# New order of step 0, of the weight work and its loads, and of the last ten steps in an attention and feed-forward layer

## The edit

Four things move; no arithmetic is added or left out.

- Step 0 and what stands just ahead of it: the last key projections are taken in two halves each, with a unit of the search behind each half, and step 0 has no search unit woven into its scores. VectorE takes the four units of that stretch in an order that fits.
- WORK has a new order. The value bias goes from step 3 to step 45 (with its GpSimd addition, which stood at the start of block 1), low from 5 to 39, the first size from 7 to 4 and the first transpose (w1) from 11 to 7; the zeroing of three tiles becomes a piece of its own at step 18; the last w2 goes from 55 to 51.
- Loads: the first three loads of w_fc, issued at step 3 before, are issued between the stores and the placing of the last key slice; the six late loads (output weight and bias, low-rank parts, gate), which stood there, are issued behind that placing.
- From the step at which the search has ended (54), TensorE does the four score banks of a step first and then all eight value products of the step before it.

```diff
@@ -333,12 +333,12 @@
         table.lend(("v", 7))
 
 
-        WORK = ((3, "value_bias", 0), (5, "low", 0), (7, "size", 0), (9, "size", 1), (11, "w1", 0), (12, "size", 2),
-                (13, "w1", 1), (15, "size", 3), (17, "w1", 2), (19, "size", 4), (20, "w1", 3), (21, "size", 5),
-                (23, "w1", 4), (24, "size", 6), (27, "w1", 5), (28, "size", 7), (29, "w1", 6), (31, "w1", 7),
-                (32, "u", 0), (33, "half_size", 0), (35, "half_size", 1), (39, "w2", 0), (41, "w2", 1),
-                (43, "half_size", 2), (44, "ut", 0), (45, "half_size", 3), (47, "ut", 1), (49, "scale", 0),
-                (51, "w2", 2), (55, "w2", 3))
+        WORK = ((4, "size", 0), (5, "size", 1), (7, "w1", 0), (9, "size", 2), (11, "w1", 1), (12, "size", 3),
+                (15, "w1", 2), (17, "size", 4), (18, "zeros", 0), (19, "w1", 3), (20, "size", 5), (21, "size", 6),
+                (23, "w1", 4), (25, "size", 7), (27, "w1", 5), (28, "w1", 6), (29, "w1", 7), (30, "u", 0),
+                (31, "half_size", 0), (33, "half_size", 1), (35, "ut", 0), (36, "ut", 1), (37, "w2", 0),
+                (39, "low", 0), (41, "w2", 1), (43, "half_size", 2), (44, "half_size", 3), (45, "value_bias", 0),
+                (47, "scale", 0), (49, "w2", 2), (51, "w2", 3))
 
         def weight_uses(what, n):
             return {"value_bias": [("vo",)], "low": [("low",)], "w1": [("w1", n)], "ut": [("ut", n)],
@@ -509,16 +509,17 @@
                                    stop=(k == KC - 1))
                 ins.then_inc(s_projected, 1)
 
-            def other_keys(s, t):
+            def other_keys(s, t, half=None):
                 first, end, _, _ = TILES[t]
-                i, bank = lend(("rk", s, t))
+                i, bank = lend(("rk", s, t)) if half in (None, 0) else (USE["rk", s, t][0], banks[USE["rk", s, t][0]])
                 if s == 0 and t == 0:
                     e.wait_ge(s_const_k, 16)
-                for k in range(KC):
+                for k in range(KC) if half is None else (half,):
                     convolved(s, k)
                     ins = e.matmul(bank[0:end - first, :], kw[:, k, first:end], xd[:, s, k, :], start=(k == 0),
                                    stop=(k == KC - 1))
-                ins.then_inc(s_filled[i], 1)
+                    if k == KC - 1:
+                        ins.then_inc(s_filled[i], 1)
 
             def values_of(pair):
                 i, bank = lend(("v", pair))
@@ -838,23 +839,29 @@
             values_of(6)
             done = max_scores(done, 36)
             place_max(0)
-            other_keys(3, 0)
+            for k in range(KC):
+                other_keys(3, 0, k)
+                done = max_scores(done, done + 2)
             for step, (b, j) in enumerate(STEP):
                 at, end = (2 * goal[step] if step else done), 2 * goal[step + 1]
                 for gp in range(GP):
-                    if at < end:
+                    if at < end and step:
                         score_and_search(step, gp, at)
                         at += 2
                     else:
                         score_pair(step, gp)
                     if step == 0 and gp == 0:
-                        other_keys(3, 1)
-                        at = max_scores(at, at + 2)
+                        for k in range(KC):
+                            other_keys(3, 1, k)
+                            at = max_scores(at, at + 2)
                         values_of(7)
                     if gp == GP - 1:
                         max_scores(at, end)
-                    if step > 0:
+                    if 0 < step < SEARCH_END:
                         times_v(step - 1, gp)
+                if step >= SEARCH_END:
+                    for i in range(2):
+                        times_v(step - 1, i)
                 if j == BLOCK_STEPS[b] - LEAD + 1 and b + 1 < NB:
                     place_max(b + 1)
                 if j == 2 and b > 0:
@@ -1182,12 +1189,14 @@
             reduce_max(14, 16)
             combine_max(0)
             split_max(0)
-            reduce_max(16, 19)
+            reduce_max(16, 20)
             lower_keys(3, 0)
-            reduce_max(19, 20)
+            reduce_max(20, 21)
             lower_keys(3, 1)
+            reduce_max(21, 22)
             for step, (b, j) in enumerate(STEP):
-                reduce_max(goal[step], goal[step + 1])
+                if step:
+                    reduce_max(goal[step], goal[step + 1])
                 if j == BLOCK_STEPS[b] - LEAD and b + 1 < NB:
                     combine_max(b + 1)
                     split_max(b + 1)
@@ -1583,12 +1592,19 @@
 
             def weights(what, n):
                 if what == "low":
-
-                    j, k = USE["low",]
-                    e.wait_ge(s_filled[j], k + 1)
+                    split_low()
+                elif what == "zeros":
+
+                    for s in range(2):
+                        e.wait_ge(s_kout[s], STORES * 16)
                     for zeros in (u_turned, *y3):
                         e.memset(zeros[:, :].bitcast(F32), 0.0).then_inc(s_low_zero, 1)
-                    split_low()
+                elif what == "value_bias":
+                    i, k = USE["vo",]
+                    e.wait_ge(s_emptied[i], k + 1)
+                    e.wait_ge(s_own_norm, TT)
+                    e.tensor_tensor(own[:, :, :], own[:, :, :], ob_all[:, :].unsqueeze(1).broadcast_to([P, TT, C]),
+                                    ALU.add).then_inc(s_biased, 1)
                 elif what == "size":
                     scales_of_fc(n)
                     ternary_of_fc(n)
@@ -1634,13 +1650,6 @@
             for step, (b, j) in enumerate(STEP):
                 if j == 2 and b > 0:
                     divide_sums(b - 1)
-                if step == BEGIN[1]:
-
-                    i, k = USE["vo",]
-                    e.wait_ge(s_emptied[i], k + 1)
-                    e.wait_ge(s_own_norm, TT)
-                    e.tensor_tensor(own[:, :, :], own[:, :, :], ob_all[:, :].unsqueeze(1).broadcast_to([P, TT, C]),
-                                    ALU.add).then_inc(s_biased, 1)
                 if step in weights_at:
                     weights(*weights_at[step])
                 if step in tail_at and tail_at[step] == "project":
@@ -1724,10 +1733,7 @@
                 e.dma_start(proj_rows, w_proj[c * P:(c + 1) * P, :]).then_inc(s_wrow[c], 16)
 
             def weights(what, n):
-                if what == "value_bias":
-                    for f in range(AHEAD):
-                        load_fc(f)
-                elif what == "w1":
+                if what == "w1":
                     load_fc(n + AHEAD)
                     if n == FT - 1:
                         load_proj(0)
@@ -1770,13 +1776,15 @@
             for s in range(NSC):
                 store_keys(s)
                 if s == NSC - 1:
-
-                    for dst, src in ((ob_all[:, :], row_of_all(o_b).broadcast_to([P, C])),
-                                     (ow[:, :, :], contraction(o_wT)), (fbT[:, :], fast_bT), (vlr[:, :], v_lr),
-                                     (u_all[:, :, :], u_rows.rearrange("p (f r) -> p f r", r=R)),
-                                     (gate_all[:, :], row_of_all(gate).broadcast_to([P, 1]))):
-                        e.dma_start(dst, src).then_inc(s_late, 16)
+                    for f in range(AHEAD):
+                        load_fc(f)
                 place_keys(s)
+
+            for dst, src in ((ob_all[:, :], row_of_all(o_b).broadcast_to([P, C])),
+                             (ow[:, :, :], contraction(o_wT)), (fbT[:, :], fast_bT), (vlr[:, :], v_lr),
+                             (u_all[:, :, :], u_rows.rearrange("p (f r) -> p f r", r=R)),
+                             (gate_all[:, :], row_of_all(gate).broadcast_to([P, 1]))):
+                e.dma_start(dst, src).then_inc(s_late, 16)
             for step, (b, j) in enumerate(STEP):
                 if j == BLOCK_STEPS[b] - LEAD + 1 and b + 1 < NB:
                     place_max(b + 1)
```

## The computation

```python
def _L0_attn_ref(x, ...):                     # x (1, 4096, 256), 16 heads of 16
    q = x @ q_w.T + q_b
    xd = conv(x, conv_w, stride 2, padding 1, one filter per channel) + conv_b   # 2048 keys
    k = xd @ k_w.T + k_b
    v = xd @ v_w.T + v_b
    att = softmax(q @ k.T * scale)            # per head, 4096 x 2048
    return (att @ v) @ out_w.T + out_b

def _bitlinear(x, w):
    scale = clip(mean(abs(w), axis=1), 1e-05)
    return x @ (clip(round(w / scale), -1, 1) * scale).T

def _L0_ffn_ref(x, ...):                      # hidden 1024, rank 16
    h = _bitlinear(x, w_fc) + gate * (x @ v.T @ fast_b.T @ u.T)
    r = relu(h)
    return _bitlinear(r * r, w_proj)

x = x + _L0_attn_ref(_layernorm(x))
x = x + _L0_ffn_ref(_layernorm(x))
```

## The kernel as it stood

| | us |
|---|---|
| median of 3 runs | 315.49 (313.27 to 317.97) |
| the profiled execution | 313.49 |
| its span, slowest core (core 6) | 312.0 |
| spans of all cores | 306.1 to 312.0 |
| PE busy | 284.3 (91%) |
| DVE busy | 232.3 (74%) |
| ACT busy | 206.3 (66%) |
| POOL busy | 116.9 (37%) |

### One profiled run, no edit

The page is one execution under the profiler, slowest core; times in us unless marked ns, Lnnn a source line. Parts: engine busy times, 40 slices in busy tenths (PEclk is TensorE's granted clock), DMA queues, the critical chain, the costliest instruction groups (busy, mean ns, idle before and its releaser), DMA issues.

```text
span 312.0 us, 7431 instructions; the slowest of 8 cores (306.1 to 312.0 us)
## 1 busy us (share of the span) xinstructions
PE 284.3 (91%) x2349; PEld 164.9 (53%) x2349; DVE 232.3 (74%) x355; ACT 206.3 (66%) x407; POOL 116.9 (37%) x152
## 2 busy tenths in 40 slices
PE   3876999999977999998999999988999999898984
PEld 3732655535454554554555554544555554556974
DVE  1789987887786557898899998887889852581455
ACT  1168796333455447998989989877988868564061
POOL 8234550300000024888585581785268600200000
PEclk9999999999998558999999999999999999999999
DMA  5980356416697700000000002001000000000001
GB/s 129 328 284 34 83 161 169 97 34 145 176 196 139 151 1 3 9 28 4 19 18 21 2 3 67 4 3 41 28 4 0 2 3 2 2 2 2 1 34 36
DMA packets 13413, 19.24 MB, mean 62 GB/s; under 512 B 1920, under 2 KB 6848, under 8 KB 13376
## 3 DMA queue, kind: packets, MB, share of 16 engines
q1 hardware_dynamic: 13088, 18.69, 23.0%
q10 hardware_dynamic: 288, 0.08, 0.2%
HBM read 14.05 MB, written 4.46 MB: 59 GB/s over the span
## 4 chain that ended last, share of the span: by engine, by line
PE 58%; DVE 10%; issue 7%; DMA 6%; ACT 6%; POOL 5%; SPq 5%; DVEq 0%; POOLq 0%; ACTq 0%
PE bank L646 17%; PE bank L627 11%; PE wide L567 7%; PE bank L508 4%; DVE maxes L985 3%; ACT ring L1320 3%; DMA k_parts<-k_split 3%; DVE stats L903 2%; SPq L1685 2%; DMA gate_all<-gate 2%; DMA own<-x_own 2%; PE bank L532 2%; PE bank L519 2%; PE wide L609 1%; PE bank L609 1%
## 5 line engine op out<-in xcount | busy, mean ns | idle before, releaser
L985 DVE TENSOR_REDUCE maxes<-wide 128x2 f32<-128x1024 f32 x128 | 155.2, 1225 | 28.5 <-PE wide L567 27.2
L1320 ACT ACTIVATE ring<-bank 128x512 f32<-128x512 f32 x231 | 125.4, 598 | 32.4 <-PE bank L627 21.0
L567 PE MATMUL wide<-keys,queries 50*128 50x512 f32 x256 | 92.3, 468 | 0.0
L627 PE MATMUL bank<-queries,keys 50*128 50x256 f32 x432 | 84.1, 315 | 4.5 <-DVE maxes L985 2.7
L646 PE MATMUL bank<-ring,values 128*17 128x256 f32 x1008 | 82.2, 399 | 1.9 <-ACT oT L1326 0.7
L627 PEld LDWEIGHTS bank<-queries,keys 50*128 50x128 f32 x432 | 57.0, 195 | 46.9 <-issue 46.6
L567 PEld LDWEIGHTS wide<-keys,queries 50*128 50x128 f32 x256 | 45.0, 191 | 8.7 <-issue 8.7
L1493 POOL TENSOR_TENSOR rstd<-meanvar,half 128x4 f32<-128x4 f32 (+1 forms) x11 | 10.8, 978 | 54.2 <-DVE meanvar L911 54.2
L646 PEld LDWEIGHTS bank<-ring,values 128*17 128x17 f32 x1008 | 17.2, 96 | 20.4 <-issue 7.5
L1590 POOL MEMSET u_turned<- 128x1024 f32 x1 | 1.0, 956 | 51.7 <-PE bank L670 51.7
L1506 POOL TENSOR_TENSOR rden<-oT,inverse 128x8 f32<-128x8 f32 x7 | 11.6, 1661 | 22.1 <-ACT oT L1351 21.5
(11 more groups left out here) (192 smaller groups left out, 366.9 us busy)
## 6 DMA issues: line engine op xcount, KB each, us to landing
x_early<-x SPq DMA_DIRECT2D x4, 512.0 KB, 11.2
x_late<-x SPq DMA_DIRECT2D x4, 512.0 KB, 13.2
k_parts<-k_split SPq DMA_DIRECT2D x8, 256.0 KB, 3.9
keys<-k_parts SPq DMA_DIRECT2D x16, 128.0 KB, 4.1
keys<-k_parts SPq DMA_DIRECT2D x8, 256.0 KB, 5.3
k_parts<-k_split SPq DMA_DIRECT2D x8, 128.0 KB, 5.1
prep<-w_fc SPq DMA_DIRECT2D x8, 128.0 KB, 2.0
prep<-w_proj SPq DMA_DIRECT2D x2, 512.0 KB, 3.5
```

Of the source, the lines that this page charges most:

```text
L567: ins = e.matmul(wide[n % 2][:, half_rows * BANK:(half_rows + 1) * BANK], queries[rows, q // QT, hp, q % QT * P:(q % QT + 1) * P], keys[ro ...
L627: ins = e.matmul(bank[:, i * nq * P:(i + 1) * nq * P], keys[rows, hp, kt * P:(kt + 1) * P], queries[rows, q0 // QT, hp, :])
L985: e.tensor_reduce(maxes[:, BLOCKS[b][0], q, 2 * gp:2 * gp + 2, at], wide[n % 2][:, :].rearrange("p (j n) -> p j n", j=2), AX_X, ALU.max) \
L1320: e.activation(probs[n % RING], banks[USE["s", n][0]], ACT.Exp).then_inc(s_exp, 1)
```

## Measured

Run time went down by 4.4%.

The changed kernel takes 301.14 us (median) against 315.74 us: the ratio is 0.956, with a 95% interval of 0.949 to 0.963. One of the four executions of the changed kernel was a slow one, 320.58 us with a mean clock of 0.88 to 0.89 on cores 0 to 3, and the ratios of this document leave such executions out.

The account below looks back on a forecast made before the run. TensorE was taken to set the pace; about 2 us of wait, 1 us of slow product and up to 5.6 us of slow steps, 8 us in all, lead from 315.5 to 307.5 us, range 302.5 to 313 us.

Parts of the forecast that it names:

- The wait for the late loads in step 3: Value bias product in step 3: without TensorE's idle gap, about 2 us of wait and 1 us of slow product saved.
- Some slow-clock time comes from other, earlier gaps, and may stay: Ahead of step 3: part of the half-clock time has other causes and may remain; no size given.
- the new step 0: Step 0: first search units move ahead of the scores, which keeps VectorE fed; counted among the small rest.
- an even exchange of slots: Weight work, low-rank product included: keeps its amount and gets slots 1 to 4 steps elsewhere; counted among the small rest.
- The four slow steps: Steps between 102 and 120 us, about 4.4 us each: up to 4 x 1.4 = 5.6 us saved at full clock.
- The forecast's 3.0 us for a step at full clock: Next 47 steps, weight work included: some 140 us at full clock, from 20 steps in 60 us.
- The last ten steps: Four scores ahead of eight value products let ScalarE start earlier: 0.5 us counted of 2.9 us waits for scores.
- The rival: First turned weight three steps behind its ternary work: TensorE waits for GpSimd, clock falls there; about 313 us, or 317.

## Review

### Why the prediction was right in its direction and missed the size

The main cause of the gain: before, TensorE ran dry in three places between 84 and 115 us, and behind them its granted clock fell to 0.50, on each of the eight cores of the profiled execution behind at least one of them. The change takes away all three, and the clock stays at 1.00 there. A kernel before in which only those three places were mended took 304.1 us against 315.7 us; the new order of the value products gives the other 3.0 us (304.1 us without it, 301.1 us with it). Where the parts were undone one by one, the changed kernel took 304.3 us with the old step 0 and 313.0 us with the old weight work and loads. It is the half clock that costs, far more than the waits: in 26 further executions of the kernel before, a core kept a mean clock of 1.000 ten times, and ended at 302.2 to 304.8 us then, while the slowest core of the profiled one, at 0.966, ended at 312.0.

- **The wait for the late loads in step 3: right, and too small a share.** The forecast took the wait for six late loads in step 3, and the slow stretch behind it, for nearly the whole gain, and it saw them on core 6, where TensorE waited 2.00 us. On the eight cores before the wait was 1.97 to 3.24 us on three, 0.85 us on one, and nothing on four, which came late because their clock had already fallen. Moving the value bias product alone out of step 3 took that wait from all cores and gave 312.4 us, against 314.0 for the kernel before in the same series, which is not clear of the noise, where the forecast's terms for this step come to some 8 us. Six cores still had half clock behind one or both of the other two gaps.
- **"Some slow-clock time comes from other, earlier gaps, and may stay": wrong.** The earlier gap is the 1.35 us for which the scores of step 1 wait for the maxima, which VectorE starts late since the search units of step 0 were woven into its scores. Five of eight cores had the half clock directly behind it. The forecast counted the new step 0 only as feeding VectorE. It takes that gap away: with the old step 0 put back alone, the gap of 1.35 us came back on all eight cores, the half clock on six of them, and the time rose by 3.2 us. What it saves at full clock is small, since step 0 is 1.1 us shorter but begins 0.6 us later on core 6.
- **The third gap was not seen.** The low-rank product in step 5 held a bank that the scores of step 6 wanted, and TensorE idled 1.06 us for VectorE's read of it on six cores; on two of them the clock fell behind it. The forecast treated its move to step 39 as an even exchange of slots. With the value bias moved alone the kernel took 312.4 us, with this gap and the one of step 1 mended as well 304.1 us: the two places that the forecast put at nothing are what kept the time up.
- **The four slow steps: right mechanism; the low-rank product was left out of the sum.** From step 4 to step 8 core 6 took 18.1 us before and 11.1 us after: 7.0 us where 5.6 were forecast for the clock. Cores 1 and 5 of the kernel before, at full clock in these steps, took 12.7 and 12.6 us, so the clock's part is some 5.4 us, and some 1.5 us is the low-rank product and its wait, which left these steps. The forecast's 3.0 us for a step at full clock was too high: the 46 steps from 8 to 54 took 130.7 us, 2.8 us each.
- **The last ten steps: wrong mechanism and wrong size.** The forecast gave 0.5 us for an earlier start of ScalarE. Measured are 3.0 us. ScalarE's waits for scores shrink only from 10.2 to 8.1 us (the forecast had read one of its two groups). TensorE sets the pace there, and its eight scores and sixteen value passes took 1.98 us before and 1.66 us after, from start to start. That the saving is in the turns between the two shapes of matmul is read from these starts. The Trainium skill, in "TensorEngine Tiling (Array Packing)", section "Key Properties", says that changing the tiling mode drains TensorE, and scores (two row groups of 50) and values (four column groups of 17) are two modes; the trace agrees, with the 0.32 us that a step gains by one turn there and back less, though no run here separates the drain from the rest of the turn.
- **The sum.** Its own terms added to 9.1 us with the last ten steps (2 + 1 + 5.6 + 0.5) and were rounded down to 8; on core 6 the new kernel gains 14.1 us. The rest is step 0 (1.1), steps 4 to 8 (1.4), the last steps (2.8) and the wait and the product out of step 3 (3.4 instead of 3, net of what later steps lose), less 0.6 us by which step 0 began later and 0.1 us at the end. That core 6, on which all of this was counted, was the slowest core belongs to the one profiled execution: in the 26 others it never was, and each of the other cores was at least once.
- **The rival did not come.** The forecast feared that the first turned weight, three steps behind its ternary work instead of four, would make TensorE wait. TensorE waits for GpSimd nowhere behind 80 us. GpSimd needs 5.9 us for the piece on core 6, about two steps and not three, and is done at 107.2 us, 1.1 us before the transposes begin at 108.3.

The Trainium skill, in "TensorE: Matmul & The Clock Gate", section "HAM oscillation — how this bites in real kernels", describes kernels in which waits of TensorE between bursts of matmuls bring the half clock, so that each wait costs more than its own length. By that rule the trace agrees: on core 6 a wait of 2.00 us stands ahead of some 20 us at 0.50, and four steps in this stretch took 5.4 us more than on cores at full clock.

What stays open: which gap brings the clock down on which core. The same 1.35 us did it on five cores of eight before and left three alone, and the 1.06 us did it on two of the six cores that had it. That the gaps are the cause is shown both ways. Taken away, they leave no half clock from 84 to 140 us on any core, in the profiled executions of four kernels. Put back, the 1.35 us of step 1 bring it again on six cores of eight, together with the old step 0. A wait of 0.97 us near 196 us, in the kernel with only the three places mended, was followed by nearly 14 us of half clock on one core and by full clock on the other seven. A gap set in with nothing else changed was not measured.

### What to carry to other kernels

Read the granted clock and the waits of all cores, not of the slowest one: a gap that is hidden on a slow core is hidden because another one has slowed it, and mending the one in step 3 alone took the kernel from 314.0 to 312.4 us, mending all three from 315.7 to 304.1 us. Judge the clock by several executions, too: the gap of 0.97 us near 196 us brought it down on one core of eight. Price a short gap of TensorE with the slow stretch that stands behind it, and put work that borrows a bank or waits for loads where the engines ahead of it have slack. Where two kinds of small matmuls alternate and banks are free, do all of one kind and then all of the other.

### What the runs showed of the hardware that was not expected

Waits of 1.06 to 1.35 us, with TensorE otherwise busy, stood ahead of a fall to the half clock (core 7 of the kernel with the old weight work had 1.06 us and no longer one, and then more than 12 us at 0.50). One of 0.97 us did so on one core of the kernel with only the three places mended, while its other seven cores and all eight of the kernel before kept full clock behind the same wait. Waits of 0.65 us and 0.21 us in step 1 of the changed kernel were followed by full clock on all cores. And turning between score and value matmuls costs TensorE time that no wait shows: 0.32 us a step for one exchange of order.
